# Layer 0's experts and the adding of their rows as one phase, with a first weighting step on ScalarE

## Chip, cores and metric

The kernel runs on all 8 NeuronCores of one Trainium2 chip. The metric is the device time in microseconds of the slowest core. Engines are called by the profile's names: PE is TensorE's matmul (PEld its weight load), DVE is VectorE, ACT is ScalarE, POOL is GpSimd, SP is SyncE.

## What is computed

Two layers of a MetaFormer on `x` of shape (2, 256, 48, 48). Each layer is an attention block and a mixture of 8 experts, both with a residual. The stage in question is the end of layer 0's mixture:

```python
def _L0_ffn_ref(x, Wr, br, ln_g, ln_b, W1, b1, W2, b2):
    ...
    probs = jax.nn.softmax(xt @ Wr + br, axis=-1)
    top_p, top_idx = jax.lax.top_k(probs, 2)
    weights = top_p / top_p.sum(axis=-1, keepdims=True)
    ...
    h = jax.nn.gelu(jnp.einsum('end,edh->enh', xe, W1) + b1[:, None, :], approximate=False)
    y = jnp.einsum('enh,ehd->end', h, W2) + b2[:, None, :]
    ...
    sel = jnp.take_along_axis(y_tok, top_idx[:, :, None], axis=1)
    out = (weights[:, :, None] * sel).sum(axis=1)
    return out.reshape(B, S, D)
...
t = t + _L0_ffn_ref(_ln_t(t), ...)
```

Each token goes through its two best experts only, and the two results are added with their routing weights, together with the weighted biases `b2`, onto the residual.

## The kernel before

**Layout.** In layer 0's mixture each core works on all 2304 tokens (N) of one image; the residual `x_cm` lies in SBUF with channels on partitions. 2304 tokens are 18 tiles of 128 tokens (TT) or 6 chunks of 384 (NCH, CH; SUB = 3 tiles to a chunk). C = 256 channels are CT = 2 runs of 128.

**Order of the work.** There is no scheduler: each phase of the program is one block with a hand-written instruction list for each engine, and semaphores between them. A phase ends with a drain on each engine and a barrier over all of them (the profile puts both to L114, the `with self.nc.Block()` of `Core.block`). The next phase starts on SP with the clearing of old semaphores.

**The experts' phase** (`sorted_experts`, L1841). The tokens have been sorted by expert into 26 tiles, 17 wide (256 slots) and 9 narrow (128). For every tile POOL gathers the token rows from DRAM (L1832) and loads the 2 MB of expert weights (L1874), both by indirect DMA; PE turns the rows (L1909), multiplies by W1 in split f16 (L154 to L156), ACT applies Gelu (L1957) and rounds to f16 (L1963), DVE makes the low part (`hl`, L1991), PE multiplies by W2 (L1934 to L1936), DVE evacuates to `y` (L1980), and POOL scatters the rows to `y_tokens` in DRAM (L1881), to the place of the token and its first or second choice. POOL's list ends with a wait on both `y_stored` semaphores for the last scatters.

**The adding phase** (`add_tokens`, L2172), a phase of its own behind it. POOL clears `weights` (L2204) and `b2_rows` (L2206). SP waits for both (`cleared`), then fetches `b2` (L2194) and 18 tiles of `y_tokens` (L2200), the rows of both choices of 128 tokens, into a ring of 6 buffers `picked`; a fetch past the sixth waits until DVE has combined the tile six back. DVE copies the routing table `comb` into `weights` (L2256), PE turns it (L2216), ACT copies the turned table to SBUF (L2237). Then for each tile DVE multiplies the first choice's row by its weight (L2244) and adds the second one times its own (L2246). For each chunk PE makes, for both channel runs, the product of `b2` with the turned weights (L2227) and adds the turned `acc` tiles (L2229) in PSUM; it waits for the chunk's three combined tiles before the first of these. DVE adds the sum onto the residual (L2252), one chunk behind its combining.

The phase behind that is layer 1's layer norm; its first instructions are POOL's L346 and ACT's table load, L319.

## Time and profile before

| | us |
|---|---|
| median of 3 runs (lowest, highest) | 1469.1 (1454.09, 1491.14) |
| profiled execution, its own time | 1456.94 |
| its span, core 5, the slowest | 1455.1 |
| spans of the other cores | 1426.3 to 1453.3 |
| mean granted PE clock by core | 0.913 to 0.925 |

The profile is of one execution; its span runs from the first to the last instruction of a core, and the time of the execution is 1.8 us longer. "Granted clock" is TensorE's clock as the throttle gave it, where 1.00 is the upper level (2.4 GHz) and 0.50 the lower (1.2 GHz). In a timeline, what stands in brackets is how long the engine was idle before the instruction, and what ended that idle time; a row with "x18" merges 18 instructions. A trailing q (POOLq, SPq) is an engine's sequencer, which issues DMAs and waits.

### The profile page before, as it was taken

Reading aid. Unit: us, or ns where it says so; the run is one execution under the profiler, and the core shown is the slowest. Engines: PE = TensorE matmul, PEld = TensorE weight load, DVE = VectorE, ACT = ScalarE, POOL = GpSimd, SP = SyncE. Lnnn points to the kernel's source line nnn. Section 1 sums busy time; section 2 is a strip of 40 time slices with the busy share of each in tenths; the row PEclk is TensorE's granted clock in tenths of the full one; section 3 lists DMA queues with packets and bytes.
Section 4 is the critical chain, followed back from the end, with each engine's and each line's share of the span. In section 5 each row is a group of like instructions: output and inputs, shape, how many; then the busy total and the mean of one; then the engine's idle time right before and its main releaser. Section 6 shows DMA issues by size and latency. Waiting matters only on the chain. (4 is left out here: it accounts for less than half of the span.)

```text
span 1455.1 us, 48755 instructions; the slowest of 8 cores (1426.3 to 1455.1 us)
## 1 busy us (share of the span) xinstructions
PE 1244.5 (86%) x21443; PEld 953.4 (66%) x21443; DVE 882.8 (61%) x1597; ACT 816.4 (56%) x1338; POOL 791.7 (54%) x559
## 2 busy tenths in 40 slices
PE   5868999999999999996887999999578479798697
PEld 4542577867876776774545887888556268586566
DVE  3437888778877887751573444444266646465468
ACT  3322688788777888883344665556226535353134
POOL 3023479889777888884314434343213499930164
PEclk8886999999999999998777999999888789999779
DMA  4256122332223322220465776877053732720030
GB/s 119 88 154 136 37 74 70 108 95 71 74 70 108 96 74 70 70 94 6 153 265 187 257 262 220 271 226 260 23 176 96 202 88 61 152 56 24 1 102 31
DMA packets 86932, 171.93 MB, mean 118 GB/s; under 512 B 12296, under 2 KB 69400, under 8 KB 81088
## 3 DMA queue, kind: packets, MB, share of 16 engines
q1 hardware_dynamic: 78848, 103.01, 24.6%
q0 software_dynamic: 7872, 65.81, 13.6%
q8 instruction: 168, 2.75, 0.8%
q14 instruction: 44, 0.36, 0.1%
HBM read 130.66 MB, written 38.01 MB: 116 GB/s over the span
## 5 line engine op out<-in xcount | busy, mean ns | idle before, releaser
L976 DVE TENSOR_REDUCE part_max<-m_ps 128x1 f32<-128x512 f32 (+1 forms) x720 | 417.3, 631 | 114.9 <-PE m_ps L803 112.8
L949 ACT ACTIVATE prob<-s_ps 128x1024 f32<-128x1024 f32 x324 | 330.8, 1026 | 97.6 <-PE s_ps L822 96.7
L1058 POOL TENSOR_TENSOR prob<-prob 128x1024 f32<-128x1024 f32 x108 | 256.7, 2384 | 117.4 <-ACT prob L949 96.9
L803 PE MATMUL m_ps<-ks,qs 96*32 96x512 f16 (+1 forms) x2880 | 272.4, 373 | 14.0 <-DMA ks<-qk_scratch 11.3
L822 PE MATMUL s_ps<-qs,ks 128*32 128x256 f16 x5184 | 224.8, 275 | 15.0 <-ACT prob L949 9.0
L834 PE MATMUL acc_ps<-prob,vs 128*32 128x256 f32 x2592 | 222.3, 382 | 0.6 <-ACT taken_sb L887 0.3
L822 PEld LDWEIGHTS s_ps<-qs,ks 128*32 128x32 f16 x5184 | 169.4, 97 | 63.6 <-ACT prob L949 12.9
L1957 ACT ACTIVATE h<-h_ps,tile_bias 128x256 f32<-128x256 f32 (+1 forms) x208 | 88.6, 426 | 100.1 <-PE h_ps L156 68.2
L1991 DVE TENSOR_TENSOR hl<-h,hh 128x256 f16<-128x256 f32 (+1 forms) x208 | 78.8, 379 | 107.9 <-ACT hh L1963 98.1
L803 PEld LDWEIGHTS m_ps<-ks,qs 96*32 96x32 f16 x2880 | 105.2, 97 | 54.8 <-DVE part_max L976 25.8
L834 PEld LDWEIGHTS acc_ps<-prob,vs 128*32 128x32 f32 x2592 | 100.8, 110 | 46.5 <-ACT taken_sb L887 6.4
L1322 ACT ACTIVATE kept<-s_ps 128x768 f32<-128x768 f32 x90 | 73.0, 812 | 93.6 <-PE s_ps L1251 93.6
L1355 DVE TENSOR_SCALAR kept<-s_ps 128x768 f32<-128x768 f32 x90 | 86.0, 957 | 60.5 <-PE s_ps L1251 60.5
L1251 PE MATMUL s_ps<-qs,ks 124*32 124x192 f16 x2880 | 105.4, 250 | 14.7 <-DMA ks<-in_penalties 7.5
L154 PE MATMUL h_ps<-x,w 128*128 128x256 f16 (+1 forms) x416 | 101.9, 258 | 15.0 <-ACT h L1957 14.1
L1266 PE MATMUL acc_ps<-kept,vs 128*32 128x192 f32 x1440 | 102.1, 330 | 5.4 <-issue 4.8
L156 PE MATMUL h_ps<-x,w 128*128 128x256 f16 (+1 forms) x416 | 101.6, 257 | 0.0
L155 PE MATMUL h_ps<-x,w 128*128 128x256 f16 (+1 forms) x416 | 101.5, 257 | 0.0
L1251 PEld LDWEIGHTS s_ps<-qs,ks 124*32 124x32 f16 x2880 | 84.8, 97 | 24.6 <-issue 15.8
L1936 PE MATMUL y_ps<-w,hl 128*128 128x256 f16 x344 | 95.0, 276 | 1.3 <-issue 1.1
L1934 PE MATMUL y_ps<-w,hh 128*128 128x256 f16 x344 | 95.2, 277 | 1.1 <-issue 1.1
L1935 PE MATMUL y_ps<-w,hh 128*128 128x256 f16 x344 | 95.1, 276 | 0.0
(314 smaller groups left out, 2532.3 us busy)
## 6 DMA issues: line engine op xcount, KB each, us to landing
raw<-in_L_ffn_W SPq DMA_DIRECT2D x24, 1024.0 KB, 9.2
w_scratch<-parts SPq DMA_DIRECT2D x16, 1024.0 KB, 5.1
ks<-in_penalties SPq DMA_DIRECT2D x12, 504.0 KB
ks<-qk_scratch SPq DMA_DIRECT2D x9, 576.0 KB, 9.2
v_scratch<-v_tok SPq DMA_DIRECT2D x12, 384.0 KB, 3.0
picked<-y_tokens SPq DMA_DIRECT2D x18, 256.0 KB, 4.2
w_in<-in_L_ffn_w SPq DMA_DIRECT2D x16, 256.0 KB, 3.1
qs<-qk_scratch SPq DMA_DIRECT2D x54, 64.0 KB, 6.6
```

The lines of the kernel that those rows point to most:

```text
L154: pe.matmul(out, w_hi, x_hi, start=first, stop=False)
L155: pe.matmul(out, w_hi, x_lo, start=False, stop=False)
L156: return pe.matmul(out, w_lo, x_hi, start=False, stop=last)
L803: mm = pe.matmul(m_ps[quarter * HD:(quarter + 1) * HD, n % BANKS, 0:size], qs[unit % Q_RING][0:3 * HD, h, first:first + HD], ks[unit // Q_ ...
L822: mm = pe.matmul(s_ps[i % 2][quarter * HD:(quarter + 1) * HD, h], ks[unit // Q_UNITS][:, h, first:first + HD], qs[unit % Q_RING][:, h], st ...
L834: mm = pe.matmul(acc_ps[h * HD:(h + 1) * HD, 0:QB], vs[unit // Q_UNITS][:, kt, h * HD:(h + 1) * HD], prob[:, i % PROBS, h], start=kt == 0, ...
L949: act.activation(prob[:, i % PROBS], s_ps[i % 2][:], ACT.Exp, scale=SCALE).then_inc(weighed, 1)
L976: dve.tensor_reduce(part_max[:, b, h * Q_TILES + tile, run:run + 1], m_ps[:, n % BANKS, 0:KEY_RUNS[run][1]], AX.X, ALU.max).then_inc(item_ ...
L1058: pool.tensor_tensor(prob2[:, pair % 2], prob[:, i % PROBS], prob[:, (i + 1) % PROBS], ALU.add).then_inc(paired, 1)
L1251: mm = pe.matmul(out.rearrange("p (b t) -> p b t", b=OWN_ROWS // BAND), ks[p % 2][:, h, key:key + CELL], queries_of(qs[g][:, h], block), s ...
L1266: mm = pe.matmul(acc_ps[h * HD:(h + 1) * HD, p % 2, 0:QUERIES], vs[g][:, row * CELLS + col, h * HD:(h + 1) * HD], kept[:, n % KEPT, h], st ...
L1934: pe.matmul(out, hh[:, b, m, tok], w2(j % W_RING, 0, m), start=m == 0, stop=False)
```

## The change

`add_tokens` is gone, and its work is written into the lists of `sorted_experts`.

- POOL clears `weights` and `b2_rows` behind its first weight loads, and no longer waits for `y_stored` at its end.
- DVE copies `comb` into `weights` at the second tile (`j == 1`).
- SP fetches `b2` once both are cleared, then waits for `y_stored` and fetches the 18 tiles.
- PE turns the weights behind its last expert product, into `x_ps`; the sums go to `h_ps`. Both b2 products of a chunk now come first, ahead of the wait for the combined tiles, and then the six `acc` products.
- The first weighting step is an ACT activation (Copy, with the token's weight as its scale) instead of a DVE multiply.
- Arithmetic, tile sizes, the ring of 6 and all other phases are as before.

```diff
@@ sorted_experts, sync @@
+        @block.sync
+        def _(sp):
+            sp.wait_ge(cleared, 2)
+            sp.dma_start(b2_rows[0:E, :], b2).then_inc(b2_in, 16)
+            for b in range(2):
+                sp.wait_ge(y_stored[b], 16 * halves_through(TILES - 1 - (TILES - 1 - b) % 2, 2))
+            for t in range(TT):
+                if t >= PICKED:
+
+                    sp.wait_ge(combined, t - PICKED + 1)
+                sp.dma_start(picked[:, t % PICKED], y_tokens[0:2 * N, :].rearrange("(s t p) c -> t p s c", s=2, p=P)[t]
+                             ).then_inc(fetched[t % PICKED], 16)
@@ sorted_experts, gpsimd @@
             for j in range(W_AHEAD, W_RING):
                 load_weights(j)
+            pool.memset(weights[:], 0.0).then_inc(cleared, 1)
+            pool.memset(b2_rows[:], 0.0).then_inc(cleared, 1)
             for j in range(TILES):
...
-            for b in range(2):
-                pool.wait_ge(y_stored[b], 16 * halves_through(TILES - 1 - (TILES - 1 - b) % 2, 2))
@@ sorted_experts, tensor @@
             output_products(TILES - 1)
+            pe.wait_ge(x_ready, TILES)
+            for c in range(NCH):
+                pe.wait_ge(weights_set, c + 1)
+                if c >= 2:
+
+                    pe.wait_ge(w_ready, c - 1)
+                for t in range(SUB):
+                    mm = pe.transpose(x_ps[:, c % 2, t * P:(t + 1) * P], weights[:, c * SUB + t], ident[:])
+                mm.then_inc(w_turned, 1)
+            pe.wait_ge(b2_in, 16)
+            for c in range(NCH):
+                pe.wait_ge(w_ready, c + 1)
+                if c >= 2:
+
+                    pe.wait_ge(added, c - 1)
+                for k in range(CT):
+                    pe.matmul(h_ps[:, c % 2 * CT + k, 0:CH], b2_rows[:, k * P:(k + 1) * P], turned_weights[:, c], start=True, stop=False)
+                pe.wait_ge(combined, SUB * (c + 1))
+                for k in range(CT):
+                    for t in range(SUB):
+                        mm = pe.matmul(h_ps[:, c % 2 * CT + k, t * P:(t + 1) * P], acc[:, c * SUB + t, k * P:(k + 1) * P], ident[:],
+                                       start=False, stop=t == SUB - 1)
+                mm.then_inc(summed, 1)
@@ sorted_experts, scalar @@
+            for c in range(NCH):
+                act.wait_ge(w_turned, c + 1)
+                act.activation(turned_weights[:, c], x_ps[:, c % 2, 0:CH], ACT.Copy).then_inc(w_ready, 1)
+            for t in range(TT):
+                act.wait_ge(fetched[t % PICKED], 16 * (t // PICKED + 1))
+                act.activation(acc[:, t], picked[:, t % PICKED, 0], ACT.Copy, scale=slot_weight[:, 0, t:t + 1]).then_inc(weighed, 1)
@@ sorted_experts, vector @@
+            def combine(t):
+                dve.wait_ge(weighed, t + 1)
+                dve.scalar_tensor_tensor(out=acc[:, t], in0=picked[:, t % PICKED, 1], scalar=slot_weight[:, 1, t:t + 1],
+                                         in1=acc[:, t], op0=ALU.mult, op1=ALU.add).then_inc(combined, 1)
+
+            def add(c):
+                dve.wait_ge(summed, c + 1)
+                x_of = x_cm[:, :, c * CH:(c + 1) * CH]
+                dve.tensor_tensor(x_of, h_ps[:, c % 2 * CT:(c % 2 + 1) * CT, 0:CH], x_of, ALU.add).then_inc(added, 1)
+
...
+                if j == 1:
+                    dve.wait_ge(cleared, 1)
+                    for c in range(NCH):
+                        dve.tensor_copy(weights[:, c * SUB:(c + 1) * SUB, 0:E], comb[:, c * SUB:(c + 1) * SUB, :]).then_inc(weights_set, 1)
...
             take_y(TILES - 1)
+            for c in range(NCH):
+                for t in range(c * SUB, (c + 1) * SUB):
+                    combine(t)
+                if c:
+                    add(c - 1)
+            add(NCH - 1)
```

On POOL, around the start of the experts' phase, before and then after (`in_rows` are the gathered token rows, `w` the expert weights, `y_tokens` the scattered results):

```order
L1832 DMA in_rows<-x_rows,source_row 128x512 x5
L1874 DMA w<-w_scratch,w_row 128x8192 x2
L1832 DMA in_rows<-x_rows,source_row 128x512
L1874 DMA w<-w_scratch,w_row 128x8192
L1881 DMA y_tokens<-y,target_row 10112x256 x2
```

```order
L1832 DMA in_rows<-x_rows,source_row 128x512 x5
L1897 DMA w<-w_scratch,w_row 128x8192 x2
L1911 MEMSET weights 128x2304
L1912 MEMSET b_rows 128x256
L1832 DMA in_rows<-x_rows,source_row 128x512
L1897 DMA w<-w_scratch,w_row 128x8192
L1904 DMA y_tokens<-y,target_row 10112x256 x2
```

The two memsets now stand behind the third and fourth weight loads, ahead of the fifth tile's gather.

On PE, from the last expert product on, before and then after (`y_ps` takes the last expert product; `w_ps` or `x_ps` the turned weights; `t_ps` or `h_ps` the sums):

```order
L1936 MATMUL y_ps<-w,hl 128x256
L114 UNCONDITIONAL_BRANCH
L2208 UNCONDITIONAL_BRANCH
L2216 MATMUL w_ps<-ident,weights 128x128 x18
L2227 MATMUL t_ps<-turned_weights,b_rows 128x384
L2229 MATMUL t_ps<-ident,acc 128x128 x3
L2227 MATMUL t_ps<-turned_weights,b_rows 128x384
L2229 MATMUL t_ps<-ident,acc 128x128 x3
```

```order
L1959 MATMUL y_ps<-w,hl 128x256
L1977 MATMUL x_ps<-ident,weights 128x128 x18
L1986 MATMUL h_ps<-turned_weights,b_rows 128x384 x2
L1990 MATMUL h_ps<-ident,acc 128x128 x6
L1986 MATMUL h_ps<-turned_weights,b_rows 128x384 x2
```

The block's end between the last expert product and the transposes is gone, and a chunk's two b2 products stand together ahead of its `acc` products.

On DVE, from the last evacuations on, after (before, each L2036 was a pair of L2244 and L2246):

```order
L2032 COPY y<-y_ps 128x256
L2036 SCALAR_TENSOR_TENSOR acc<-picked,slot_weight,acc 128x256 x6
L2042 TENSOR_TENSOR x_cm<-h_ps,x_cm 128x2x384
L2036 SCALAR_TENSOR_TENSOR acc<-picked,slot_weight,acc 128x256 x3
L2042 TENSOR_TENSOR x_cm<-h_ps,x_cm 128x2x384
```

One operation a tile is left on DVE, and the adds stand where they stood, one chunk behind.

## Rows read from the trace of the kernel before

**Rows 1.** The page's first line: the span, and those of all cores.

```profile
span 1455.1 us, 48755 instructions; the slowest of 8 cores (1426.3 to 1455.1 us)
```

**Rows 2.** Timeline at the seam (start us, duration us, what, idle before), core 5.

```profile
1038.39 0.27 PE L1936 MATMUL y_ps<-w,hl 128*128 128x256 f16 x1
...
1053.37 0.60 DVE L2256 COPY weights<-comb 128x24 f32<-128x24 f32 x6 [14.24 <-POOL weights L2204]
1057.00 0.35 DVE L2244 TENSOR_SCALAR acc<-picked,slot_weight 128x256 f32<-128x256 f32 x1 [3.03 <-DMA picked<-y_tokens]
...
1039.53 0.97 POOL L1881 DMA_INDIRECT y_tokens<-y,target_row  x1 [0.27 <-issue]
1051.31 2.02 POOL L2204 MEMSET weights<- 128x2304 f32 x1 [10.81 <-POOLq L114]
...
1054.09 18.63 SPq L2200 DMA_DIRECT2D picked<-y_tokens  x18
```

**Rows 3.** A window: PE, PEld, DVE, ACT, POOL busy (x), PEclk, DMA share, GB/s.

```profile
1042.00:1043.00 1.00, 0.00 (x0) 0.00 (x0) 0.00 (x0) 0.00 (x0) 0.00 (x0) 0.77 0.00 0
```

**Rows 4.** Line L114, the phase's end, 1036 to 1056 us: ns min/median/max, starts.

```profile
L114 POOLq DRAIN  x2: 404/4639/8874, 1042.2 to 1053.4; - x2
...
L114 POOLq COMPARE_BRANCH  x1: 38/38/38, 1042.0 to 1042.0; - x1
```

**Rows 5.** Landing of the fetches (tile picked), and DVE's second wait for one.

```profile
DMA to landing us min/median/max: 2.9/4.2/5.2
...
1059.29 0.35 DVE L2244 TENSOR_SCALAR acc<-picked,slot_weight 128x256 f32<-128x256 f32 x1 [0.64 <-DMA picked<-y_tokens]
```

**Rows 6.** Timeline of PE, then of DVE, inside the adding.

```profile
1060.31 1.62 PE L2227 MATMUL t_ps<-turned_weights,b_rows 128*128 128x384 f32 x2 [2.07 <-DVE acc L2246]
...
1065.56 1.25 PE L2227 MATMUL t_ps<-turned_weights,b_rows 128*128 128x384 f32 x2
...
1078.86 0.88 PE L2227 MATMUL t_ps<-turned_weights,b_rows 128*128 128x384 f32 x2 [0.35 <-issue]
...
1080.25 0.81 PE L2227 MATMUL t_ps<-turned_weights,b_rows 128*128 128x384 f32 x2
...
1069.03 0.95 DVE L2252 TENSOR_TENSOR x_cm<-t_ps,x_cm 128x768 f32<-128x768 f32 x1
...
1072.24 0.95 DVE L2252 TENSOR_TENSOR x_cm<-t_ps,x_cm 128x768 f32<-128x768 f32 x1
```

**Rows 7.** Windows of core 5 in the adding, columns as in rows 3.

```profile
1055.00:1060.00 5.00, 3.17 (x13) 2.01 (x12) 2.26 (x6) 2.49 (x6) 0.00 (x0) 0.50 0.85 259
1060.00:1066.00 6.00, 5.69 (x17) 4.40 (x18) 2.69 (x8) 0.00 (x0) 0.00 (x0) 0.50 0.91 309
1066.00:1067.00 1.00, 1.00 (x6) 0.67 (x5) 1.00 (x2) 0.00 (x0) 0.00 (x0) 0.78 0.01 2
```

**Rows 8.** Timeline of DVE: the last add of the stage.

```profile
1081.76 0.96 DVE L2252 TENSOR_TENSOR x_cm<-t_ps,x_cm 128x768 f32<-128x768 f32 x1 [2.14 <-PE t_ps L2229]
```

**Rows 9.** Core 0, line L319: first and last table load of the norms.

```profile
L319 ACT ACT_TABLE_LOAD  x3: 1283/1283/1283, 14.0 to 1053.2; - x3
```

**Rows 10.** Experts' stage: timeline of POOL and ACT, then PE's waits (us, times, longest).

```profile
793.75 0.94 POOL L1874 DMA_INDIRECT w<-w_scratch,w_row  x1 [14.35 <-PE y_ps L1936]
...
786.71 0.37 ACT L1957 ACTIVATE h<-h_ps,tile_bias 128x128 f32<-128x128 f32 x1 [0.62 <-DVE hl L1991]
...
PE h_ps L154 <- ACT h L1957: 14.1, 17, 1.7
```

**Rows 11.** Groups by form, experts' stage: xcount | busy us, mean ns | idle.

```profile
L1957 ACT ACTIVATE h<-h_ps,tile_bias 128x256 f32<-128x256 f32 x136 | 62.8, 461 | 55.3 <-PE h_ps L156 36.6 <-issue 15.4 <-remote 2.3
...
L1963 ACT ACTIVATE hh<-h 128x256 f16<-128x256 f32 x136 | 56.6, 416 | 5.3
```

**Rows 12.** Windows of core 5 behind the seam, columns as in rows 3.

```profile
1090.00:1112.00 22.00, 17.98 (x93) 13.28 (x93) 14.21 (x22) 12.31 (x22) 6.75 (x5) 0.69 0.28 56
1112.00:1150.00 38.00, 26.23 (x182) 17.87 (x179) 27.76 (x47) 30.26 (x47) 17.78 (x30) 0.93 0.69 200
```

More of the change, by code:

```diff
@@ L1838, in halves_through, with sorted_experts @@
     return sum(halves_of(n) for n in range(j % ring, j + 1, ring))
-def sorted_experts(core, x_rows, w, w_in, w_dram, w_row, tile_bias, ident16, y_tokens, source_row, target_row, rows, rows_in):
+def sorted_experts(core, x_rows, w, w_in, w_dram, w_row, tile_bias, ident16, y_tokens, source_row, target_row, rows, rows_in,
+                   x_cm, acc, ident, comb, b2, slot_weight):
     nc = core.nc
@@ L1857, in sorted_experts @@
         y_stored = [core.sem("y_stored") for _ in range(2)]
-        block = ctx.enter_context(core.block())
+        PICKED = 6
+        NCH, CH = WHOLE.nch, WHOLE.ch
+        weights = core.sb(ctx, "weights", [P, TT, P])
+        turned_weights = core.sb(ctx, "turned_weights", [P, NCH, CH])
+        b2_rows = core.sb(ctx, "b2_rows", [P, C])
+        picked = core.sb(ctx, "picked", [P, PICKED, 2, C])
+        cleared, b2_in, weights_set, w_turned, w_ready, summed, added, weighed, combined = (
+            core.sem(n) for n in ("cleared", "b2_in", "weights_set", "w_turned", "w_ready", "summed", "added", "weighed", "combined"))
+        fetched = [core.sem("fetched") for _ in range(PICKED)]
+        block = ctx.enter_context(core.block())
+        @block.sync
[9 more added lines that the diff above has]
+                             ).then_inc(fetched[t % PICKED], 16)
         def w1(ring, part, k, m):
@@ L2379, in metaformer @@
             w += [core.sb(ctx, "w", [P, 4 * W_RUN], F16) for _ in range(W_AHEAD, W_RING)]
-            sorted_experts(core, x_rows, w, w_in, w_dram, w_row, tile_bias, ident16, y_tokens, source_row, target_row, in_rows, rows_in)
-            core.end_phase()
-            acc = core.sb(ctx, "acc", [P, TT, C])
-            add_tokens(core, x_cm, acc, ident, comb, ins["L0_ffn_b2"], slots=(y_tokens, slot_weight))
+            sorted_experts(core, x_rows, w, w_in, w_dram, w_row, tile_bias, ident16, y_tokens, source_row, target_row, in_rows, rows_in,
+                           x_cm, core.sb(ctx, "acc", [P, TT, C]), ident, comb, ins["L0_ffn_b2"], slot_weight)
             core.end_phase()
```

79 lines of the change are left out of this document (removed).

## The prediction

> **What bounds the kernel now.** I read the page's first line: a span of 1455.1 us on core 5, the slowest of cores between 1426.3 and 1455.1 us [rows 1]. The change sits between two stages, so shares of the whole span say nothing about it; I went to the seam between the experts (L1841) and the adding of their rows (L2172) in order of time. On core 5 the last expert product ends at about 1038.7 us and the last scatter (L1881) starts at 1039.53 us. The next real work on any engine is POOL's memset of `weights` at 1051.31 us, after 10.81 us of idle time put down to L114, the phase's end [rows 2]. In that idle stretch all engines show 0.00 busy and the DMA queues are silent [rows 3].
>
> The rows of L114 say what the seam is. POOL leaves its program at 1042.0 us, once its wait for the scattered rows is over, and then spends 8874 ns in a DRAIN that starts at 1042.2 us and so ends at 1051.1 us [rows 4]. Behind it come the memset of 2.02 us, DVE's copies of `comb` (0.60 us), and SP's first fetch of `y_tokens` at 1054.09 us, which waits for both memsets; its data is used at 1057.00 us [rows 2].
>
> From there to the end of the last add, 1082.72 us [rows 8], three things bound the loop in turn. First the fetches: DVE waits 3.03 and 0.64 us for two of them [rows 2, 5]. Then PE: the first chunk of 384 tokens starts at 1060.31 and the second at 1065.56 us, 5.25 us for a chunk, with a granted clock of 0.50, the 1.2 GHz level. The clock began to fall between 1042 and 1043 us, in the idle seam, and came back between 1066 and 1067 us, about 5.9 us after PE took up the products [rows 3, 6, 7]. Then DVE: two operations a tile and one add a chunk make a period of 3.21 us (adds at 1069.03 and 1072.24 us), and PE, now at the upper clock, waits for it 0.35 us a chunk [rows 6].
>
> What is saved here is kept to the end. Core 0 starts the table load that follows this stage at 1053.2 us, 29.5 us before core 5 ends the stage, and the spans of the cores differ by 28.8 us [rows 1, 8, 9]: no later stage levels them.
>
> **The change, part by part.** *The seam.* The experts' block now also holds the adding, and SP waits for the scatters itself. POOL's own wait for them ended at 1042.0 us [rows 4]; SP should see that at the same time, so the first fetch goes out at 1042.1 instead of 1054.09 us: 12.0 us earlier. POOL's drain now starts after its last scatter issue, at 1040.5 us, and if it again lasts 8.9 us it ends at 1049.4 us. What hides it is the adding, which goes on for 25 us; without that cover it would cost its 8.9 us again. The memsets and the six copies leave the seam.
>
> *What moves into the experts.* POOL's memsets come behind its first weight loads, in a stretch at whose end POOL waits 14.35 us for PE, until 793.75 us: hidden, and in need of more than 14 us of new POOL work to show. DVE's six copies (0.60 us) come ahead of the second tile's subtractions, where ACT already waits 0.62 us for DVE; PE in turn waits for ACT for 14.1 us in 17 waits in this stage, so the delay can pass down to PE, in full or not at all: between 0 and 0.6 us, and I take 0.5, since a row shows that place waiting [rows 2, 10]. The 18 transposes of the weights, with ACT's six copies, took from 1053.97 to 1058.24 us before (2.07 us of idle ahead of 1060.31) at the lower clock. They now follow the last expert product at 1038.7 us, and with two b2 products for the first chunk are through by 1043.6 us at the latest. The first fetched tile comes at 1045.0 us (2.9 us after its issue, as before) [rows 2, 5, 6].
>
> A rule of the Trainium skill speaks against moving this work: the page "SBUF — State Buffer", section "SBUF: two separate sides", says that a DVE copy from SBUF to SBUF in f32 can lock GpSimd out of a port that the two share, so that DMAs issued from GpSimd get their descriptors late. The copies of `comb` are such operations, and they now run while POOL issues gathers and weight loads. By that rule POOL loses up to 0.60 us, which lies inside the 14.35 us wait [rows 10]; the sum is the same with it and without.
>
> *The first weighting step.* 18 DVE multiplies of 0.35 us each go to ACT [rows 2]. No row shows this operation on ACT; the nearest are its copy of 128x256, 0.416 us, and its Gelu with bias, 0.461 us [rows 11], so 1.2 to 1.4 us a chunk. I take 0.45 us. The three rates to set beside it: fetches, 3.15 MB or twelve tiles between 1055 and 1066 us, 0.9 us a tile and 2.7 us a chunk [rows 7]; DVE, 3.21 - 3 x 0.35 = 2.2 us a chunk; PE at the upper clock, twice the 1.39 us between the two b2 products of one chunk, 2.8 us, and 5.2 us at the lower [rows 6]. ACT is hidden at either price, and PE sets the period.
>
> *The loop worked through.* The third tile had landed at 1059.29 us, 5.2 us after the first issue; that becomes 1047.3 us, and with ACT's and DVE's step the first chunk is combined at 1048.1 us [rows 5]. PE has been idle for 4.5 us by then; in the seam before, its clock fell about 4 us after its last product [rows 2, 3], so I take it as low again. Chunk 0: acc products (half of 5.2), to 1050.7. Chunk 1: b2 products 2.6 us, to 1053.3; then acc products, 0.7 us of them until the clock returns at 1054.0 (5.9 us after 1048.1, as before), the rest at double pace, to 1055.0. Chunks 2 to 5: 4 x 2.8 = 11.2, to 1066.2. A last DVE add, 0.95 us and a hop: the stage ends at 1067.2 us instead of 1082.72 us. That is 15.5 us: 12.0 from the earlier start, 3.5 from the loop. DVE's part keeps up: its add of one chunk waits for PE's sum and the next chunk is combined within 2.2 us of that, before PE has its b2 products done (the last one by about 1063.5 us, wanted at 1064.8).
>
> *Sum.* 15.5 - 0.5 = 15.0 us. The profiled execution took 1456.94 us, 1.8 us more than its span; so 1441.9 us. That execution was 12.2 us below the median of the three runs shown, 1469.1 us; a median with the same scatter could stand that much higher, at 1454.1.
>
> **Rivals.** A: PE's clock does not come back inside the loop. For it: the clock needed steady products for 5.9 us to return, and in the new order PE stops ahead of each chunk's acc products until DVE has combined it [rows 6, 7]. Against: at 5.2 us a chunk PE falls behind the fetches at once and has no reason to stop, as between 1060 and 1066 us. Time: 1050.7 + 5 x 5.2 + 1.0 = 1077.7, 5.0 saved, 4.5 net: 1452.4 us. The Trainium skill's page "TensorE: Matmul & The Clock Gate", section "HAM oscillation — how this bites in real kernels", describes this case: bursts of products shorter than the waits between them keep the array at the low rate. By it A comes true only if PE's waits last.
>
> B: the clock does not fall at all, since transposes and b2 products carry PE to 1043.6 us and the gap behind them is 4.5 us. For it: the seam shows a fall after about as long a gap, so it could go either way. Then chunk 0 ends at 1049.5, chunk 1 at 1052.2, four more at 1063.4, the stage at 1064.4: 18.3 saved, 17.8 net, 1439.1 us.
>
> C: the change doesn't do what it says: the fetch still starts only after POOL's drain, at 1051.2 us, if the drain is what completes the scatters. Against it: POOL's wait for them was over before its drain began [rows 4]. 9.1 us of the gain go, 5.9 stay: 1451.0 us.
>
> D, slower than before: the stage hands over with PE at the lower clock, and the norm and projections of layer 1 run at it. For it: the clock dips there already, mean 0.69 from 1090 to 1112 us with PE busy 17.98 us [rows 12]. At 0.50 throughout, those 17.98 us become 24.8 (+6.8) and the 26.23 us from 1112 to 1150 us at 0.93 become 48.8 (+22.6): 29.4 us lost in the worst case, net 14.4, 1471.3 us. It decides once more than 15.0 us of this are lost. Against: in both kernels PE works right up to the seam behind the adding, and PE idles 11.8 of the 38 us, which would hide part.
>
> **How the numbers follow.** Forecast 0.66, A 0.10, B 0.15, C 0.04, D 0.05. The time is the forecast's, 1441.9 us. The range: B with the fastest run shown, 2.8 us below the profiled one, is 1436.3, and if the 0.5 us and ACT's price come out at nothing the low end is 1434; the high end covers the forecast with the median's scatter (1454.1), A and C, and A with half of that scatter, 1459. A measurement of this kernel can tell about 2% from no change; 15.0 us is 1.0%. So within 2% has 0.87. Faster by over 2% needs 29 us, which no case gives; 0.11 is for B and the forecast against runs of before that lie as high as their median here. Slower by over 2% is the far end of D with scatter, 0.02.
>
> **What would show each step.** Right: no idle 10 us after the last expert product; a POOL drain of about 9 us with the adding beside it; the first fetch within 0.5 us of the last scatter's landing; PE's clock at 0.50 for about 6 us, then DVE adds 2.8 us apart, each waiting for PE; the last add over 28.5 us after the last expert product (44.0 before). Wrong: adds 5 us apart (A); no low slice (B); the fetch after the drain (C); a lower clock and a longer norm behind the seam (D); an ACT multiply above 0.9 us, which would put ACT above the fetches; an experts' stage longer by over 1 us.

## The result, and the profile after

The changed kernel's median is 1454.9 us (22 runs), that of the kernel before 1471.1 us (22 runs). The ratio is 0.9912, with a 95% interval of 0.9883 to 0.9941: 12.9 us of 1469.1 us, between 9 and 17 us. It is faster, by less than 2%. The ratios, and what is said below of the other die, leave out executions in which one die ran at a lowered clock, the means of the steady die (named below) leave out those in which that die itself did, and the seam's own lengths, read from one profiled execution, are not touched by that.

The profiled execution took 1455.07 us against 1456.94 us before, only 1.9 us less. The page's first line, answering to [rows 1]:

```profile
span 1453.3 us, 48743 instructions; the slowest of 8 cores (1417.8 to 1453.3 us)
```

The slowest core is another one now: 7, at 1453.3 us in both kernels, while core 5 went from 1455.1 to 1444.0 us. So I read the seam first, core by core. Here is core 5 in order of time (start, duration, what, idle before), answering to [rows 2, 4, 5]; behind it the phase's end, L114, between 1036 and 1056 us, and the landing of the fetches.

```profile
1037.98 0.27 PE L1959 MATMUL y_ps<-w,hl 128*128 128x256 f16 x1
...
1039.77 0.97 POOL L1904 DMA_INDIRECT y_tokens<-y,target_row  x1 [0.27 <-issue]
...
1041.84 1.46 PE L1986 MATMUL h_ps<-turned_weights,b_rows 128*128 128x384 f32 x4
1042.27 15.73 SPq L1880 DMA_DIRECT2D picked<-y_tokens  x18
1045.11 0.51 ACT L2015 ACTIVATE acc<-picked,slot_weight 128x256 f32<-128x256 f32 x1 [2.58 <-DMA picked<-y_tokens]
1045.65 0.48 DVE L2036 SCALAR_TENSOR_TENSOR acc<-picked,slot_weight,acc 128x256 f32<-128x256 f32 x1 [6.28 <-ACT acc L2015]
...
1048.38 0.51 ACT L2015 ACTIVATE acc<-picked,slot_weight 128x256 f32<-128x256 f32 x1 [2.05 <-DMA picked<-y_tokens]
...
1049.46 2.93 PE L1990 MATMUL h_ps<-ident,acc 128*128 128x128 f32 x12 [6.16 <-DVE acc L2036]
```

```profile
L114 POOLq DRAIN  x1: 10212/10212/10212, 1039.4 to 1039.4; - x1
```

```profile
DMA to landing us min/median/max: 2.8/3.6/5.7
```

The first fetch goes out 2.5 us after the last scatter's start; before it was 14.6 us (1054.09 - 1039.53). The drain is still there: 10.2 us from 1039.4, ahead of the last scatter's own issue, so it ends at 1049.6 us, 8.9 us after the last scatter's issue ended (1039.77 + 0.97 = 1040.74). Nobody waits for it any more. PE has one gap of 6.16 us, until the third tile has landed and been weighed.

The clock over that gap, and behind it, answering to [rows 3, 7] (columns as in rows 3):

```profile
1043.00:1045.00 2.00, 0.29 (x1) 0.00 (x0) 0.00 (x0) 0.00 (x0) 0.00 (x0) 1.00 0.69 225
1045.00:1046.00 1.00, 0.00 (x0) 0.00 (x0) 0.35 (x1) 0.69 (x2) 0.00 (x0) 0.92 1.08 282
1046.00:1047.00 1.00, 0.00 (x0) 0.00 (x0) 0.62 (x2) 0.32 (x1) 0.00 (x0) 0.50 0.77 182
...
1052.00:1053.00 1.00, 1.00 (x4) 0.71 (x4) 0.58 (x1) 0.47 (x2) 0.00 (x0) 0.67 1.05 363
...
1054.00:1066.00 12.00, 11.73 (x75) 9.42 (x74) 8.19 (x16) 4.11 (x9) 0.00 (x0) 1.00 0.46 144
```

PE's last product before the gap ends at 1043.3 us; the clock leaves the 2.4 GHz level between 1045 and 1046 us, and is back between 1052 and 1053 us, about 3.2 us after the products began again. From 1054 us PE is busy 11.73 of 12 us at 1.00. The timeline of the loop, answering to [rows 6, 8], of PE, then of DVE, then the next stage's first instruction on ACT:

```profile
1055.05 1.46 PE L1986 MATMUL h_ps<-turned_weights,b_rows 128*128 128x384 f32 x4
...
1057.68 1.46 PE L1986 MATMUL h_ps<-turned_weights,b_rows 128*128 128x384 f32 x4
...
1057.88 0.96 DVE L2042 TENSOR_TENSOR x_cm<-h_ps,x_cm 128x768 f32<-128x768 f32 x1 [0.49 <-PE h_ps L1990]
...
1065.77 0.96 DVE L2042 TENSOR_TENSOR x_cm<-h_ps,x_cm 128x768 f32<-128x768 f32 x1 [1.67 <-PE h_ps L1990]
1067.01 1.28 ACT L319 ACT_TABLE_LOAD   x1 [5.31 <-PEq L114]
```

A chunk takes 2.63 us, PE sets the pace and DVE waits 0.49 us for it. The last add ends at 1066.73 us, 16.0 us earlier than before.

**Where the gain went in the profiled execution.** The means over the eight cores, stage by stage, in the two profiled executions (us). The norm's row runs from its table load (L319) to the first table load of its projections (L468).

| | before | after | difference |
|---|---|---|---|
| up to the experts' first Gelu (unchanged code) | 771.3 | 773.6 | +2.3 |
| experts, first to last Gelu | 244.4 | 247.6 | +3.2 |
| last Gelu to last scatter | 7.3 | 7.3 | 0.0 |
| last scatter to the norm's table load (the seam) | 42.8 | 27.0 | -15.8 |
| norm of layer 1 | 25.8 | 27.2 | +1.4 |
| the rest | 349.2 | 349.5 | +0.3 |
| span | 1440.8 | 1432.2 | -8.6 |

The seam is 13.1 to 17.2 us shorter on every core. The experts' +3.2 comes from one die. On cores 0 to 3 the phase took 235.6 to 236.1 us before and 235.5 to 236.4 us after; on cores 4 to 7 it took 245.9 to 256.4 us before and 243.9 to 269.4 us after. Core 7's own rows (line with its 208 Gelus, first and last start), of before and then of after, show how the slowest core lost its gain:

```profile
L1957 ACT ACTIVATE h<-h_ps,tile_bias x208: 349/457/476, 773.5 to 1029.1; 128x256 f32<-128x256 f32 x68, 128x128 f32<-128x128 f32 x36
```

```profile
L2003 ACT ACTIVATE h<-h_ps,tile_bias x208: 351/458/477, 771.0 to 1040.4; 128x256 f32<-128x256 f32 x68, 128x128 f32<-128x128 f32 x36
```

That is 255.6 us, then 269.4 us: 13.8 us more, against 13.1 us saved in its seam. A Gelu takes as long as before (457 and 458 ns in the median), so it is waiting that grew. Whether that came from the change is what the repeats below ask (e1, e9, and e5 with e6).

The norm's +1.4 goes with the clock. Core 7 again, the table loads that bound the norm and the window between them, of before and of after (columns as in rows 3):

```profile
1077.24 1.28 ACT L319 ACT_TABLE_LOAD   x1 [21.66 <-PEq L114]
1101.34 1.28 ACT L468 ACT_TABLE_LOAD   x1 [3.49 <-PE qk_ps L156]
...
1077.24:1101.34 24.10, 18.53 (x91) 13.20 (x92) 16.62 (x26) 12.42 (x20) 12.78 (x10) 0.74 0.47 108
```

```profile
1075.26 1.28 ACT L319 ACT_TABLE_LOAD   x1 [5.22 <-PEq L114]
1103.14 1.28 ACT L468 ACT_TABLE_LOAD   x1 [2.65 <-PE qk_ps L156]
...
1075.26:1103.14 27.88, 22.13 (x91) 17.84 (x92) 17.76 (x26) 12.31 (x20) 12.65 (x10) 0.69 0.36 93
```

The same 91 products keep PE busy for 18.53 us at a mean clock of 0.74, then for 22.13 us at 0.69, and the norm takes 24.1, then 27.9 us. The same happens the other way on core 4 (28.9 us at 0.67, then 24.7 us at 0.79). Over the cores the norm takes 23.1 to 28.9 us before and 24.7 to 29.3 us after. In the 112 norms of all fourteen profiled executions (eight cores each), those at a mean clock of 0.80 or more take 22.9 to 24.9 us, those below 0.70 take 26.6 to 29.9 us.

### The profile page after: what moved, and what is told of

It reads as the page before. It is cut to its first block and busy times, and to the rows that moved or that the text cites. A ratio compares the mean times of both kernels' runs of the same rounds, so it can differ in the third digit from the quotient of the medians.

```text
span 1453.3 us, 48743 instructions; the slowest of 8 cores (1417.8 to 1453.3 us)
## 1 busy us (share of the span) xinstructions
PE 1248.4 (86%) x21443; PEld 959.0 (66%) x21443; DVE 873.5 (60%) x1579; ACT 826.9 (57%) x1356; POOL 791.5 (54%) x559
## 3 DMA queue, kind: packets, MB, share of 16 engines
q1 hardware_dynamic: 78848, 103.01, 24.6%
## 5 line engine op out<-in xcount | busy, mean ns | idle before, releaser
L803 PE MATMUL m_ps<-ks,qs 96*32 96x512 f16 (+1 forms) x2880 | 276.1, 373 | 14.5 <-DMA ks<-qk_scratch 11.6
L822 PE MATMUL s_ps<-qs,ks 128*32 128x256 f16 x5184 | 226.8, 275 | 14.6 <-ACT prob L949 9.1
L803 PEld LDWEIGHTS m_ps<-ks,qs 96*32 96x32 f16 x2880 | 107.3, 97 | 55.0 <-DVE part_max L976 25.8
L154 PE MATMUL h_ps<-x,w 128*128 128x256 f16 (+1 forms) x416 | 102.3, 259 | 23.5 <-ACT h L2003 23.2
L1251 PE MATMUL s_ps<-qs,ks 124*32 124x192 f16 x2880 | 106.3, 250 | 13.1 <-DMA ks<-in_penalties 7.0
L1251 PEld LDWEIGHTS s_ps<-qs,ks 124*32 124x32 f16 x2880 | 85.2, 97 | 24.9 <-issue 15.5
```

Source lines behind the costliest of these rows:

```text
L154: pe.matmul(out, w_hi, x_hi, start=first, stop=False)
L803: mm = pe.matmul(m_ps[quarter * HD:(quarter + 1) * HD, n % BANKS, 0:size], qs[unit % Q_RING][0:3 * HD, h, first:first + HD], ks[unit // Q_ ...
L822: mm = pe.matmul(s_ps[i % 2][quarter * HD:(quarter + 1) * HD, h], ks[unit // Q_UNITS][:, h, first:first + HD], qs[unit % Q_RING][:, h], st ...
L1251: mm = pe.matmul(out.rearrange("p (b t) -> p b t", b=OWN_ROWS // BAND), ks[p % 2][:, h, key:key + CELL], queries_of(qs[g][:, h], block), s ...
```

## The experiments

All were timed in five rounds beside the kernel before on the same chip. e1 to e4 ran on one chip, e5 to e12 on another. Two measures are used beside the ratio. The *seam* is the time from a core's last scatter to the norm's table load, and its second part, from the first fetch on, is the *loop*; both are means over eight cores of the profiled execution (42.8 and 28.3 us before, 27.0 and 24.5 us after). The *steady die* is the die whose cores take 235 to 237 us for the experts: cores 0 to 3 on the first chip, cores 4 to 7 on the second. Its mean span over the executions scatters far less than the slowest core's time, which sits on the other die.

| run | ratio, 95% interval | steady die against before, us | seam | loop |
|---|---|---|---|---|
| e1 after, repeated | 0.9879 (0.9833 to 0.9924) | -16.1 | 27.4 | 24.9 |
| e2 seam alone | 0.9875 (0.9831 to 0.9920) | -13.4 | 30.6 | 28.1 |
| e3 loop alone | 0.9975 (0.9928 to 1.0022) | -6.7 | 37.4 | 22.8 |
| e4 wait moved | 0.9966 (0.9926 to 1.0007) | -1.5 | 40.7 | 27.8 |
| e5 before, light weights | 0.9988 (0.9952 to 1.0025) | -0.1 | 42.5 | 27.9 |
| e6 after, light weights | 0.9876 (0.9826 to 0.9925) | -16.4 | 27.0 | 24.5 |
| e7 gap filled | 0.9851 (0.9805 to 0.9896) | -16.4 | 25.5 | 23.0 |
| e8 b2 ahead, filled | 0.9887 (0.9835 to 0.9938) | -17.8 | 25.7 | 23.2 |
| e9 after, third time | 0.9874 (0.9816 to 0.9931) | -15.4 | 27.0 | 24.5 |
| e10 ring of 12 | 0.9888 (0.9846 to 0.9929) | -13.7 | 26.8 | 24.3 |
| e11 e8 with ring of 12 | 0.9858 (0.9776 to 0.9940) | -15.2 | 25.6 | 23.1 |
| e12 three chunks ahead | 0.9836 (0.9767 to 0.9905) | -19.2 | 24.2 | 21.7 |

A mean of the steady die carries a standard error of 0.6 to 2.3 us (the largest is e11's); what stands behind +- is such an error.

**e1 and e9: the changed kernel as it is,** on the other two occasions. No edit.

> The changed kernel again, beside the kernel before on the same chip. My theory T: from the last scatter's issue to the next phase's table load each core takes 13 to 17 us less than before (26 to 28 us instead of 41 to 44), every time, and the time falls by 13 to 16 us, ratio 0.989 to 0.991; that single executions scatter by more than this is the experts' phase of cores 4 to 7, in both kernels alike. Rival R: the experts' phase itself became longer through what moved into it (7 us on core 6, 11 us on core 7 between the two profiles), so that in this run too cores 4 to 7 show an experts' phase (first Gelu to last) longer by 5 us or more than the same cores before, 252 to 256 us, and the ratio is above 0.993.

> The changed kernel once more, as the partner of the three below on this chip. T: on the die whose cores show the short experts' phase (235 to 237 us), its spans are 15 to 17.5 us under those of the kernel before in the mean over executions; my forecast's 15.0 us would be that less 0 to 2. Rival: the 12.9 us of the first comparison is the true size, and the quiet die shows 12 to 14 us.

The steady die is 16.1 +- 1.5 and 15.4 +- 1.2 us faster, the other die 15.5 +- 2.3 and 17.8 +- 2.2 us, and the ratios are 0.9879 and 0.9874. The first comparison's 0.9912 lies within their intervals. e1's profiled execution has an experts' phase of 306 and 322 us on cores 6 and 7 and so can't answer by itself whether that phase grew; the ratio and the spans speak against it. The three ratios say that the change is worth 13 to 19 us, the steady die 15 to 16 us, and the 1.9 us between the two profiled executions is no measure of it: the experts' phase of one die differs between single executions by as much.

**e2: the seam alone.** One stage as in the change, but DVE does both weighting steps and PE does a chunk's b2 products only once the chunk is combined, as before.

```diff
             for c in range(NCH):
                 pe.wait_ge(w_ready, c + 1)
+                pe.wait_ge(combined, SUB * (c + 1))
...
-                pe.wait_ge(combined, SUB * (c + 1))
-                for k in range(CT):
...
-            for t in range(TT):
-                act.wait_ge(fetched[t % PICKED], 16 * (t // PICKED + 1))
-                act.activation(acc[:, t], picked[:, t % PICKED, 0], ACT.Copy, scale=slot_weight[:, 0, t:t + 1]).then_inc(weighed, 1)
...
             def combine(t):
+                dve.wait_ge(fetched[t % PICKED], 16 * (t // PICKED + 1))
+                dve.tensor_scalar(acc[:, t], picked[:, t % PICKED, 0], slot_weight[:, 0, t:t + 1], None, ALU.mult).then_inc(weighed, 1)
```

> The merged phase, but with the loop as before: DVE does the first weighting step and PE makes a chunk's b2 products after the wait for its tiles. T: the first fetch still leaves within 0.5 us of POOL's former wait, 12 us earlier than before, and the loop from first fetch to last add takes its old 28.6 us less at most 1 us; time 11 to 12.5 us below before, 3 to 5 us above the changed kernel. Rival: the loop order is what gives the gain and this one gains under 6 us.

Two of DVE's adds, core 5:

```profile
1082.85 0.95 DVE L2040 TENSOR_TENSOR x_cm<-h_ps,x_cm 128x768 f32<-128x768 f32 x1
1086.07 0.95 DVE L2040 TENSOR_TENSOR x_cm<-h_ps,x_cm 128x768 f32<-128x768 f32 x1
```

The first fetch goes out 2.5 us after the last scatter (14.6 before): 12.1 us are the seam's. The loop takes 28.1 us, as long as before (28.3), and DVE's adds stand 3.2 us apart again. On the steady die e2 is 2.7 +- 1.6 us slower than e1, where I had expected 3 to 5 us; the slowest core's time can't tell the two apart.

**e3: the loop alone.** Two stages and the drain as before, but ACT does the first weighting step and the b2 products come ahead of the wait.

```diff
-                if slots:
-                    pe.wait_ge(combined, SUB * (c + 1))
...
+                pe.wait_ge(combined, SUB * (c + 1))
+                for k in range(CT):
...
+            for t in range(TT):
+                act.wait_ge(fetched[t % RING], 16 * (t // RING + 1))
+                act.activation(acc[:, t], picked[:, t % RING, 0], ACT.Copy, scale=slots[1][:, 0, t:t + 1]).then_inc(weighed, 1)
...
-                dve.wait_ge(fetched[t % RING], 16 * (t // RING + 1))
-                dve.tensor_scalar(acc[:, t], picked[:, t % RING, 0], slot_weight[:, 0, t:t + 1], None, ALU.mult).then_inc(weighed, 1)
```

> Two phases as before, but ScalarE does the first weighting step and b2's products stand ahead of the wait for the tiles. T: the loop from first fetch to last add is 3.5 to 4.5 us shorter than 28.6 us and nothing else changes: ratio 0.997 to 0.998. If the b2 products now run at the lower clock while the first tiles are fetched, 1 to 2 us more can come off (ratio 0.996). Rival: PE's order and DVE's share do not matter because the fetches bound the loop: 28.6 us stays within 1 us.

The loop takes 22.8 us: 5.5 us less than before, and 1.7 us less than in the changed kernel. The timeline of PE on core 5, and two windows of it (columns as in rows 3), say why:

```profile
1063.98 4.63 PE L2216 MATMUL w_ps<-ident,weights 128*128 128x128 f32 x18 [14.94 <-DVE weights L2257]
1068.41 1.67 PE L2225 MATMUL t_ps<-turned_weights,b_rows 128*128 128x384 f32 x4
1071.13 1.60 PE L2229 MATMUL t_ps<-ident,acc 128*128 128x128 f32 x12 [1.05 <-DVE acc L2247]
...
1068.00:1069.00 1.00, 1.00 (x5) 0.80 (x4) 0.00 (x0) 0.84 (x2) 0.00 (x0) 0.58 0.67 204
1069.00:1070.00 1.00, 1.00 (x4) 0.33 (x2) 0.43 (x2) 0.94 (x3) 0.00 (x0) 1.00 0.98 339
```

The 18 transposes of the weights still stand in this seam, beside the first fetches. They carry PE over the wait, the clock is back at 1.00 by 1069 us, and the first chunk's products find it so, with a gap of 1.05 us before them instead of 6.16. In the kernel before the same transposes, from 1053.6 us on, had been followed by 2.07 us of idle PE [rows 6] and the clock had stayed at 0.50 until 1066 us; here b2 products follow them at once. The change moved the transposes to a place where they cost nothing and, by that, left the loop without what keeps PE busy here over the wait. I had expected 3.5 to 4.5 us, with 1 to 2 us more if the b2 products ran beside the first fetches; that is what came. Both e2 and e3 change ACT's step and PE's order together, so what each gives by itself is not shown.

**e4: the wait alone.** The kernel before, with the wait for the scatters moved from POOL to SP in the same block.

```diff
+        @block.sync
+        def _(sp):
+            for b in range(2):
+                sp.wait_ge(y_stored[b], 16 * halves_through(TILES - 1 - (TILES - 1 - b) % 2, 2))
...
-            for b in range(2):
-                pool.wait_ge(y_stored[b], 16 * halves_through(TILES - 1 - (TILES - 1 - b) % 2, 2))
```

> Before, with only the wait for the scattered rows moved from POOL to SP. T: POOL's drain starts right after the last scatter's issue, 1.5 us earlier, but ends near the same time, as it took 10.2 us in the changed kernel when started there and 8.9 us when started after the wait; the phase ends 0 to 1.5 us earlier and the time stays within 1.5 us of before: it is hiding the drain, not starting it earlier, that pays. Rival: the drain has a fixed length of 8.9 us, and the phase ends 1.5 us or more earlier.

Core 5: POOL's timeline, then the phase's end, L114, between 1026 and 1046 us.

```profile
1033.03 0.97 POOL L1886 DMA_INDIRECT y_tokens<-y,target_row  x1 [0.27 <-issue]
1043.13 2.02 POOL L2207 MEMSET weights<- 128x2304 f32 x1 [9.13 <-POOLq L114]
...
L114 POOLq DRAIN  x2: 404/5309/10214, 1032.7 to 1045.2; - x2
```

The drain starts 1.3 us sooner than the last issue ends and lasts 10.2 us instead of 8.9 us, so it ends at 1042.9 us, 8.9 us after that issue's end (1034.00). In the changed kernel it is 8.9 us again. In the kernel before it ended at 1051.1, 10.6 us after (1040.50), because the wait came first. The phase ends 1.7 us earlier on every core, a little more than the 0 to 1.5 us that I had expected, and what the rival said: the drain's 8.9 us are fixed, once they are counted from the end of POOL's last issue or, where it waits, of its wait. That is all a moved wait brings: the end has to stop being waited for.

**e5 and e6: light weights.** Both kernels, with the weights loaded from the fifth tile on cut to an eighth of their bytes. This leaves out loading the rest of the weights; the instructions stay. Their lines are the same in both:

```diff
-                pool.indirect_dma_start(w[j % W_RING][:], None, w_dram, bass.IndirectOffsetOnAxis(ap=w_row[:, tile:tile + 1], axis=0)
+                cols = 4 * W_RUN if j < W_RING else W_RUN // 2
+                rows_of = w_dram if j < W_RING else w_dram.rearrange("r (a b) -> (r a) b", b=cols)
+                pool.indirect_dma_start(w[j % W_RING][:, 0:cols], None, rows_of, bass.IndirectOffsetOnAxis(ap=w_row[:, tile:tile + 1], axis=0)
```

> The kernel before, but from the fifth tile on each weight load brings only an eighth of the bytes (so the products use wrong weights: it leaves out loading them). T: the experts' phase of cores 4 to 7 (244 to 270 us in the profiles so far, 235 to 236 on cores 0 to 3) is longer and scattered because of the weight loads; light, all eight cores show 234 to 237 us, single executions agree within 0.5% and the time falls by 15 to 30 us. Rival: the phase differs for another reason (the data's split among the experts, PE's clock) and cores 4 to 7 stay over 5 us longer.

> The changed kernel with the same light weight loads. T: the same fall as in the light version of before, and against that version 13 to 17 us less time, now visible in nearly every execution (ratio of the two medians 0.988 to 0.991). Rival: the change's own cost in the experts' phase shows here, as an experts' phase longer by 0.5 us or more than in the light version of before, and a difference of the medians under 12 us.

My theory was that the weights' bytes make the long experts' phase of one die. It fell in the main: with an eighth of the bytes that die still takes 242.8 to 258.9 us, the steady one 235.2 to 236.0 us. A small part may be theirs, as that die's span is 4.0 +- 1.9 us shorter in e5 than in the kernel before, and the steady one's is not. From the waits of PE between 776 and 1020 us, on core 1 of the long die and then on core 4 of the steady one (us, times, longest), those in front of the first products of a sum in `h_ps`:

```profile
PE h_ps L154 <- issue: 9.4, 7, 1.8
PE h_ps L154 <- ACT h L1959: 4.8, 12, 0.8
```

```profile
PE h_ps L154 <- ACT h L1959: 1.3, 3, 0.8
```

On the long die PE stands seven times, for up to 1.8 us, before something that the profile doesn't name. The pair does tell something else: e6 against e5 is -16.3 +- 1.0 us on the steady die and -12.6 +- 2.1 us on the other, so the gain of the change is there on both; whether the other die keeps all of it these errors don't tell.

**e7: the gap filled.** Nine products whose sums nobody reads, ahead of PE's first wait.

```diff
+                if c == 0:
+                    pe.wait_ge(w_ready, NCH)
+                    for _ in range(9):
+                        pe.matmul(x_ps[:, 0, 0:CH], b2_rows[:, 0:P], turned_weights[:, 0], start=True, stop=True)
                 pe.wait_ge(combined, SUB * (c + 1))
```

> The changed kernel with nine more products ahead of the first wait for combined tiles, into a PSUM bank nobody reads, so that PE works on until the first tiles are combined. T: the granted clock stays 1.00 through the loop, chunk 0's acc products take 1.35 instead of 2.7 us, and first fetch to table load is 1.6 to 2.5 us shorter than the changed kernel's 23.2 to 26.0 us on the same core. Rival: PE's clock does not matter since the fetches bound the loop: under 0.5 us.

PE's timeline on core 5 and a window of it (columns as in rows 3):

```profile
1017.82 5.97 PE L1990 MATMUL x_ps<-turned_weights,b_rows 128*128 128x384 f32 x18
1023.63 1.50 PE L1994 MATMUL h_ps<-ident,acc 128*128 128x128 f32 x12
...
1020.00:1024.00 4.00, 4.00 (x16) 2.46 (x15) 1.94 (x4) 2.29 (x5) 0.00 (x0) 1.00 1.00 338
```

The clock stays at 1.00 and the first chunk takes 1.50 instead of 2.93 us. The loop is 23.0 us, 1.5 less than 24.5 (I had expected 1.6 to 2.5): the price of the fallen clock in the changed kernel. The spans of the steady die (-16.4 us, as e6) don't show so little beside their error.

**e8, e10, e11: more b2 products ahead, and a longer ring.** e8 is e7 with the b2 products of the first two chunks ahead of the wait and seven filling products; e10 is the changed kernel with room for twelve fetched tiles; e11 is e8 with that ring.

```diff
+            for c in range(2):
+                b2_products(c)
+            pe.wait_ge(w_ready, NCH)
+            for _ in range(7):
+                pe.matmul(x_ps[:, 0, 0:CH], b2_rows[:, 0:P], turned_weights[:, 0], start=True, stop=True)
```

```diff
-        PICKED = 6
+        PICKED = 12
```

> The changed kernel with the b2 products of chunks 0 and 1 both made ahead of the first wait, and seven filling products behind them. T: as with filling alone, and 1.3 us more from the second chunk's b2 products leaving the loop, but then DVE and the ring of six fetches bound it: first fetch to table load 22 to 23 us on every core, 2 to 3.5 us under the changed kernel. Rival: PE's order of b2 products is worth nothing once the clock is up: within 0.3 us of the filled version.

> The changed kernel with 12 instead of 6 buffers for fetched tiles. T: in the changed kernel PE sets the period once its first chunk is through (2.63 us a chunk without a gap), so a deeper ring alone gives under 0.7 us between first fetch and table load (22.8 to 25.5 us on the cores). Rival: the fetches are what binds and it gives 1.5 us or more.

> Filling products, the b2 products of chunks 0 and 1 ahead, and a ring of 12. With the clock up, ACT waited up to 1.35 us for single tiles and PE 0.86 us for the third chunk; T: the deeper ring removes that, first fetch to table load 20.8 to 22 us, 1 to 2 us under the ring of 6 with the same order (22.5 to 24.2), 2.5 to 4 us under the changed kernel. Rival: the DMA queues' rate is the limit, not the ring: within 0.5 us of the ring of 6.

None of them moves anything: loops of 23.2 us (e7: 23.0), 24.3 us (24.5 without the long ring) and 23.1 us. For e8 I had expected 22 to 23 us and for e11 at most 22 us, and missed both; in both the rival came true. My reading, which no run here takes apart: b2 products done ahead save PE work only where PE is behind, and here tiles come at their own pace at first, after which PE has 2.63 us for each chunk that is left.

**e12: three chunks ahead.** e11, with a third place for sums in the bank that the experts' output used, b2 products of chunk c + 2 behind the acc products of chunk c, and five filling products.

```diff
+        def sums_of(c):
+            return (h_ps[:, 0:CT], h_ps[:, CT:2 * CT], y_ps[:])[c % 3]
...
+            pe.wait_ge(y_ready, TILES)
...
+                if c >= 3:
+                    pe.wait_ge(added, c - 2)
...
-            for c in range(2):
+            for c in range(3):
                 b2_products(c)
...
+                if 3 <= c + 2 < NCH:
+                    b2_products(c + 2)
```

> As the one before, but the b2 products of three chunks ahead of the first wait (the third in the PSUM bank of the experts' outputs), each later chunk's right behind the acc products two chunks back, and five filling products. T: PE then has 6 x 1.34 + 3 x 1.29 = 12 us of work left from the first combined chunk, less than the fetches need, so the fetches set the end: first fetch to table load 20 to 21.3 us, 0.5 to 1.3 us under the one before. Rival: within 0.3 us of it.

PE's timeline on core 7:

```profile
1019.66 1.50 PE L2001 MATMUL h_ps<-ident,acc 128*128 128x128 f32 x12
1021.36 1.60 PE L2001 MATMUL h_ps<-ident,acc 128*128 128x128 f32 x12 [0.20 <-DVE acc L2049]
...
1029.35 1.50 PE L2001 MATMUL h_ps<-ident,acc 128*128 128x128 f32 x12
1030.69 1.50 PE L2001 MATMUL y_ps<-ident,acc 128*128 128x128 f32 x12
```

Chunks 0 and 1, and chunks 4 and 5, now follow each other with no b2 products between. The loop is 21.7 us (I had expected 20 to 21.3), the seam 24.2 us, and the steady die is 19.2 +- 1.4 us faster than before, 3.8 +- 1.4 us faster than the changed kernel. This is the best version found; its ratio of 0.9836 can't be told from e1's by itself.

## Why the prediction was right or wrong

**The base of the sum was the step that failed.** The sum gave 15.0 us, and I took it from the profiled execution: 1456.94 - 15.0 = 1441.9 us. The median of the kernel before is 1469.1 us in the runs shown and 1471.1 us in 22 of them, so that one execution lay 12 to 14 us below it. Against the median, 1441.9 us says 27 us saved, where 13 to 19 us were measured; the median of the changed kernel, 1454.9 us, is 13.0 us above the forecast. The working had this in it: it named 1454.1 us as what a median with the runs' scatter could show, and then did not use it for the predicted time. Of the 22 executions the ten longest (1475.9 us and more) lift the median; that of the other twelve is 1465.4 us, still 8 us above the profiled one. What lifts that the runs don't settle; the stage that differs most between executions is the experts' phase of one die, by 13.8 us on core 7 in the two compared above.

**The seam: right.** 12.0 us were predicted; 12.1 are shown by the two traces and by e2. POOL's drain hides beside the adding, as said, and ends at 1049.6 us (1049.4 predicted). It is recorded from 1039.4 us on, ahead of the last issue, and not from 1040.5 us; that it would last 8.9 us was right only when counted from the end of the last issue, as in e4.

**The loop: right in size, out of sums that were off in three terms.** 3.5 us were predicted, 3.7 are shown (28.26 to 24.54, over the cores), and 2.7 +- 1.6 us by e1 against e2. The third tile landed 6.1 us after the first issue (5.2 predicted), so the first chunk began at 1049.46 and not at 1048.1 us. The clock came back 3.2 us after PE took up products, not 5.9 us (in the kernel before it had in fact been 6.1 us from the first chunk's start, 1060.31 to 1066.4 us, and 12.8 us from the first transpose, with one gap of 2.07 us between them). The pace was 2.63 us a chunk, not 2.8. The first chunk's start, 1.4 us late, costs that much; the others give it back and 0.5 us more, so that the sum came out as near as it did is in part luck. ACT's multiply took 0.51 us (0.45 taken, within the bound of 0.9).

**What moved into the experts: about 0.3 us on the steady die, where 0.5 us was taken.** Its phase takes 235.5 to 236.4 us after and 235.6 to 236.1 us before, and the means of that die over the profiled executions are 236.0 us for the ten kernels with one stage and 235.7 us for the four with two, 0.28 +- 0.08 us apart. The other die's cores average 252 to 263 us in the profiled executions of the kernels with one stage (e1's left aside) and 251 to 256 us in those with two, but over the executions its span is 12.6 to 17.8 us shorter with errors of 2 us, close to the steady die's 15.4 to 16.4; a loss of a few us on that die is neither shown nor excluded. On the steady die nothing beyond those 0.3 us shows of DVE's six copies, for which the row with a wait of 0.62 us had made me careful. By the section "SBUF: two separate sides" of the Trainium skill's page "SBUF — State Buffer" the copies can also hold up POOL's loads and gathers. The runs can't show whether that happened, since POOL has more slack than the copies last.

**Rivals.** A, the clock not coming back in the loop, did not happen: PE's one long wait there is the 6.16 us ahead of the first chunk. The Trainium skill's page "TensorE: Matmul & The Clock Gate", section "HAM oscillation — how this bites in real kernels", speaks of bursts shorter than the waits between them; the trace agrees in that the loop, with PE busy 11.73 of 12 us, stays at the upper level. B, the clock not falling, did not happen either in the changed kernel; e7 makes it happen, and it is worth 1.5 us, not the 2.8 us that the prediction gave it. C, the fetch behind the drain, is excluded by the timeline.

**D, a lower clock in the next norm, is partly there, but not by the way that was given for it.** The prediction took it as a far case that costs up to 29 us and left it out of the sum. Its mechanism, a handover at the lower clock, did not happen: over the last 5 us before the norm's table load the clock is at 1.00 on every core of all fourteen profiled executions, and it falls only inside the norm. The norm itself takes 27.2 us instead of 25.8 us, as a mean over the cores. The repeats point the same way: the four kernels that keep the two stages show means of 24.6 to 26.1 us, the ten with one stage 25.5 to 29.2 us, with 1 to 7 us between the cores of each, and the two groups are 1.7 +- 0.5 us apart. Why the norm should run lower behind one stage no run shows; e7, e8, e11 and e12, whose loops stay at 1.00 throughout, average 26.9 us as well. The seam's 15.8 us less 1 to 2 us would be some 14 us; the steady dies show 15.4 to 16.4 us, with errors of 0.8 to 1.5 us. These agree only within their errors, so what D costs stays open.

## What to carry to other kernels

Where a phase ends behind DMAs issued by POOL, look for its drain: 8.9 us here, counted from the last issue or from the wait behind it, and it costs nothing once work that doesn't wait for it shares the phase. Products that are moved out of a seam could have kept PE's clock up for the stage behind it, as they do in e3, so price the clock with them. Where one stage varies by more than the change is worth, compare stage by stage and on the cores that are steady, and take a forecast's base from the same runs as the number that it is held against.

## What the runs showed of the hardware

The experts' phase takes 235 to 237 us on one die and 241 to 276 us on the other (e1's 306 and 322 us left aside), with and without the change, and which die it is depends on the chip: cores 4 to 7 on one, cores 0 to 3 on the other, with the same data on the same cores. So it is not the data; e5 shows that it is not the bytes of the weights in the main either: with an eighth of them 7 to 23 us are left. The cause stays open, as no run took the scatters or the gathers apart.

The clock fell 2.5 us after PE's last product in this seam, where it had been about 4 us before, and came back 3.2 us after PE took up work, where it had been 6.1 us. In the next norm, whose work is the same on every core, windows show it at the lower level for about 3 us at a stretch on core 0 of the kernel before, whose norm takes 23.1 us, and for 23 us (1048 to 1071 us, all at 0.50) on core 3 of the changed kernel, whose norm takes 29.3 us.
